# The last 32 rows of w_qkv loaded, centred and multiplied later in a transformer block

**Profiler page.** The page is one execution under the profiler, slowest core; times in us unless marked ns, Lnnn a source line. Parts: engine busy times, 40 slices in busy tenths (PEclk is TensorE's granted clock), DMA queues, the critical chain, the costliest instruction groups (busy, mean ns, idle before and its releaser), DMA issues.

```text
span 123.9 us, 2993 instructions; the slowest of 8 cores (121.9 to 123.9 us)
## 1 busy us (share of the span) xinstructions
PE 110.4 (89%) x900; PEld 74.2 (60%) x900; DVE 82.0 (66%) x198; ACT 73.1 (59%) x127; POOL 42.8 (35%) x68
## 2 busy tenths in 40 slices
PE   3999798888989988797998998999989998999990
PEld 1345556664964423453434255547979997999980
DVE  3518958796985889788699765656657547790042
ACT  0422363436964587767997787878971548465520
POOL 5600140200000221779996337020261650564400
PEclk9999999999999999999999999999999999999998
DMA  2989997008999140000000000000000000020002
GB/s 55 179 230 215 242 207 164 4 0 274 245 248 316 50 150 3 0 8 3 3 0 5 3 1 1 5 0 3 3 5 0 0 5 0 0 95 5 0 0 95
DMA packets 5272, 8.74 MB, mean 71 GB/s; under 512 B 989, under 2 KB 3463, under 8 KB 5258
## 3 DMA queue, kind: packets, MB, share of 16 engines
q1 hardware_dynamic: 4416, 8.04, 24.9%
q10 hardware_dynamic: 842, 0.52, 2.7%
HBM read 7.93 MB, written 0.59 MB: 69 GB/s over the span
## 4 chain that ended last, share of the span: by engine, by line
PE 56%; DVE 16%; issue 10%; DMA 9%; ACT 4%; ACTq 2%; DVEq 1%; POOL 1%; POOLq 0%
DMA wm<-in_L_cond_b_mod 9%; PE ps_a L449 5%; PE ps_a L500 3%; PE ps_d L500 3%; PE ps_c L594 2%; PE ps_c L587 2%; PE ps_c L586 2%; DVE neg_max L1159 2%; PE ps_b L293 2%; PE ps_b L482 2%; PE ps_d L620 2%; PE ps_d L613 2%; PE ps_d L614 2%; PE ps_c L482 2%; PE ps_c L597 1%
## 5 line engine op out<-in xcount | busy, mean ns | idle before, releaser
L1159 DVE TENSOR_REDUCE neg_max<-ps_a 128x2 f32<-128x512 f32 x32 | 21.4, 685 | 4.7 <-PE ps_a L449 4.5
L293 PE MATMUL ps_b<-blank 128*128 128x512 f16 (+1 forms) x75 | 20.6, 420 | 1.9 <-DVE blank L1254 1.9
L1396 POOL TENSOR_TENSOR g_lo<-squares,g_hi 128x256 fp32r<-128x256 f32 x17 | 12.8, 757 | 17.9 <-ACT g_hi L900 17.5
L1399 POOL TENSOR_TENSOR w_lo<-w_raw,w_hi 128x288 fp32r<-128x288 f32 (+1 forms) x15 | 12.7, 879 | 5.8 <-ACT w_hi L883 3.1
L293 PEld LDWEIGHTS ps_b<-blank 128*128 128x128 f16 (+1 forms) x75 | 7.7, 114 | 11.1 <-issue 6.6
L449 PE MATMUL ps_a<-kT,qT 54*128 54x256 f16 x64 | 11.5, 271 | 1.5 <-DVE neg_max L1159 1.4
L868 ACT ACTIVATE probs<-ps_b,score_scale 128x1024 f32<-128x1024 f32 x8 | 8.9, 1111 | 3.7 <-PE ps_b L482 3.7
L1373 POOL TENSOR_TENSOR rstd<-var_eps,neg_half 128x2 f32<-128x2 f32 x4 | 2.8, 692 | 22.4 <-DVE var_eps L1020 22.4
L449 PEld LDWEIGHTS ps_a<-kT,qT 54*128 54x128 f16 x64 | 3.7, 93 | 10.7 <-issue 10.2
L894 ACT ACTIVATE squares<-ps_c,b_cols 128x256 f32<-128x256 f32 x13 | 6.1, 471 | 6.1 <-PE ps_c L597 6.1
L868 ACT ACTIVATE probs<-ps_c,score_scale 128x1024 f32<-128x1024 f32 x8 | 8.9, 1110 | 0.3 <-PE ps_c L482 0.2
(11 more groups left out here) (259 smaller groups left out, 281.0 us busy)
## 6 DMA issues: line engine op xcount, KB each, us to landing
wm<-in_L_cond_w_mod SPq DMA_DIRECT2D x1, 1296.0 KB, 16.9
w_raw<-in_L_cond_w SPq DMA_DIRECT2D x1, 1296.0 KB, 10.9
w_raw<-in_L_cond_w SPq DMA_DIRECT2D x1, 1152.0 KB, 7.1
wq_raw<-in_L_cond_w_qkv SPq DMA_DIRECT2D x3, 288.0 KB, 7.5
wm<-in_L_cond_w_mod SPq DMA_DIRECT2D x1, 648.0 KB
res<-in_x SPq DMA_DIRECT2D x2, 288.0 KB, 11.1
gates<-gates_scratch SPq DMA_DIRECT2D x2, 288.0 KB, 3.5
out_x<-gated SPq DMA_DIRECT2D x4, 144.0 KB, 1.8
```

Of the source, the lines that this page charges most:

```text
L293: pe.matmul(dst[0:cols, 0:BANK], blank[:, 0:cols], blank[:, :], start=True, stop=True)
L1159: dve.tensor_reduce(neg_max[s][:, quad // 2, qt, parity, j:j + 2], ps_a[:, BANK * parity:BANK * (parity + 1)].rearrange("p (j n) -> p j n" ...
L1396: pool.tensor_tensor(g_lo[s][:, m, :], g_full[:, n % G_BUFS, :], g_hi[s][:, m, :].bitcast(F32), ALU.subtract).then_inc(g_lo_kept, 1)
L1399: pool.tensor_tensor(lo, raw, hi.bitcast(F32), ALU.subtract).then_inc(done, 1)
```

**Starting point.**

| what | value |
|---|---|
| time, median of 3 | 125.1 us (124.93 to 125.19) |
| profiled execution | 125.41 us, span 123.9 us |
| busy: PE, DVE, ACT, POOL | 110.4, 82.0, 73.1, 42.8 us |
| granted TensorE clock, 0 to 90 us | 1.00 |
| second tile of w_qkv: VectorE released by its load | 9.08 us, after 2.25 us idle |
| loads, 8 to 12 us | 219 GB/s |
| last rows of w_qkv | 3 loads, 108 KB each on the page (110,592 bytes) |
| first tile's last step of q, k, v ends; second tile's | 23.26 us; 26.02 us |
| transposes of q and k of sequence 0 start | 35.15 us, released by VectorE |

**Computes.**

```python
mod = silu(c) @ w_mod + b_mod                      # (16, 6*288)
sh_msa, sc_msa, g_msa, sh_mlp, sc_mlp, g_mlp = split(mod, 6)
xn = ln(x) * (1 + sc_msa) + sh_msa
q, k, v = heads(xn @ w_qkv + b_qkv)                # (288, 864)
q, k = ln(q, g_q), ln(k, g_k)                      # over the 18 of a head
o = softmax(q @ k.T * 18**-0.5) @ v
x = x + g_msa * (o @ w_proj + b_proj)
x = x + g_mlp * (gelu((ln(x) * (1 + sc_mlp) + sh_mlp) @ w1 + b1) @ w2 + b2)
```

**Change tried.** The four loads of `wq_raw_c` move from ScalarE's queue to SyncE's, behind w_v; the two small loads of g_q and g_k move there too, behind the second sequence. On VectorE the centring of the last rows moves behind the first sequence's low part, and the low part of weight tile 1 moves ahead of the columns. ScalarE's copies of the last rows go behind its modulated x. On TensorE sequence 0 takes the products with low weights before those with low tokens, does steps 0 to 5 of both token tiles and then step 6 of both, and the warm-up blanks are 9 instead of 17, then none instead of 2, 8 instead of 7, and 9 new ones behind the products.

```diff
--- before.py
+++ after.py
@@ -252,7 +252,11 @@
                 sp.dma_start(res[0][:, :, :], x_t[0]).then_inc(x_in[0], 16)
                 sp.dma_start(wm[0:KM, :, 0:2 * HID], wm_rows[:, :, 0:2 * HID]).then_inc(wm_a_in, 16)
                 sp.dma_start(wq_raw[:, :, 2 * HID:], two_tiles(w_qkv)[:, :, 2 * HID:]).then_inc(wv_in, 16)
+                load_last_rows(wq_raw_c, w_qkv, wqc_in)
+                sp.dma_start(wq_raw_c[CB:CK, :], b_qkv.partition_broadcast(2)).then_inc(wqc_in, 16)
                 sp.dma_start(res[1][:, :, :], x_t[1]).then_inc(x_in[1], 16)
+                sp.dma_start(gqk[:, 0, :], g_q.partition_broadcast(P)).then_inc(g_in, 16)
+                sp.dma_start(gqk[:, 1, :], g_k.partition_broadcast(P)).then_inc(g_in, 16)
                 sp.dma_start(wm[0:KM, :, 2 * HID:], wm_rows[:, :, 2 * HID:]).then_inc(wm_b_in, 16)
                 sp.wait_ge(qkv_done, 2)
                 sp.dma_start(w1_raw[:, :, :], two_tiles(w1)).then_inc(w1_in, 16)
@@ -368,7 +372,7 @@
                 def qkv(s, t, first, last):
 
                     tok, dst = qkv_rows(s, t)
-                    order = (0, 1, 2, 3, 4, 5, 6) if s == 0 else (0, 1, 4, 5, 2, 3, 6)
+                    order = (0, 1, 4, 5, 2, 3, 6)
                     for step in order[first:last]:
                         k = step % 2
                         if t == 0 and step < 2:
@@ -622,17 +626,19 @@
                         mm.then_inc(down_done, 1)
 
                 pe.wait_ge(blank_set, 1)
-                keep_warm(17)
+                keep_warm(9)
                 keep_warm(26, ps_b, 3 * SLOT // 2)
                 pe.wait_ge(id_set, 2)
                 pe.wait_ge(dve_set, 2)
                 modulate(0)
-                keep_warm(2, ps_b)
                 turn_x(0)
                 turn_mod(0)
-                keep_warm(7, ps_b)
-                qkv(0, 0, 0, 7)
-                qkv(0, 1, 0, 7)
+                keep_warm(8, ps_b)
+                for t in range(TT):
+                    qkv(0, t, 0, 6)
+                for t in range(TT):
+                    qkv(0, t, 6, 7)
+                keep_warm(9, ps_c)
                 turn_x(1)
                 modulate(1)
                 gate_rows_of()
@@ -900,15 +906,10 @@
                     act.activation(g_hi[s][:, m, :], g_full[:, n % G_BUFS, :], ACT.Copy).then_inc(g_hi_kept, 1)
 
                 act.dma_start(c_in[:, :, :], cond.rearrange("(p k) b -> p k b", k=3)).then_inc(cond_in, 16)
-                for r in range(3):
-                    act.dma_start(wq_raw_c[r * REST:(r + 1) * REST, :], w_qkv[2 * P:HID, :]).then_inc(wqc_in, 16)
-                act.dma_start(wq_raw_c[CB:CK, :], b_qkv.partition_broadcast(2)).then_inc(wqc_in, 16)
                 act.dma_start(wm[KM:KM + 1, 2, :], b_mod.rearrange("(a n) -> a n", a=1)).then_inc(wm_a_in, 16)
                 act.preload_act_table_set("natural_log_exp_and_others")
                 act.wait_ge(cond_in, 16)
                 act.activation(e_T[:, :, :], c_in[:, :, :], ACT.Exp, scale=-1.0).then_inc(silu_e, 1)
-                act.dma_start(gqk[:, 0, :], g_q.partition_broadcast(P)).then_inc(g_in, 16)
-                act.dma_start(gqk[:, 1, :], g_k.partition_broadcast(P)).then_inc(g_in, 16)
 
                 def keep_wq_hi(k):
                     act.wait_ge(centred, k + 1)
@@ -916,9 +917,6 @@
 
                 keep_wq_hi(0)
                 keep_wq_hi(1)
-                act.wait_ge(rest_centred, 1)
-                act.activation(wq_c[:, :, 0:HID], two_halves(wq_raw_c[:, 0:2 * HID]), ACT.Copy).then_inc(wqc_hi_done, 1)
-                act.activation(wq_c[:, :, HID:HALF], two_halves(wq_raw_c[:, 2 * HID:]), ACT.Copy).then_inc(wqc_hi_done, 1)
                 act.dma_start(wp_raw_c[CB:CK, :], b_proj.partition_broadcast(2)).then_inc(wp_in, 16)
                 act.dma_start(b2_all[:, :], b2.partition_broadcast(P)).then_inc(b2_in, 16)
                 act.dma_start(b1_cols[:, :], b1).then_inc(b1_in, 16)
@@ -928,6 +926,9 @@
                     act.activation(wq_hi[:, k, :, HID:HALF], two_halves(wq_raw[:, k, 2 * HID:]), ACT.Copy).then_inc(wv_hi_done, 1)
                 modulated_hi(0, 0, x_thirds, x_turned, X_MARKS, xt_full_kept, xt_hi_kept)
                 modulated_short(0, 0, x_thirds, x_turned, X_MARKS, xc_hi_kept, xc_full_kept)
+                act.wait_ge(rest_centred, 1)
+                act.activation(wq_c[:, :, 0:HID], two_halves(wq_raw_c[:, 0:2 * HID]), ACT.Copy).then_inc(wqc_hi_done, 1)
+                act.activation(wq_c[:, :, HID:HALF], two_halves(wq_raw_c[:, 2 * HID:]), ACT.Copy).then_inc(wqc_hi_done, 1)
                 square(0, 0)
                 keep_raw(0, 0)
                 keep_v(0, 0)
@@ -1266,6 +1267,17 @@
                 dve.tensor_tensor(cT[0:KM, :, 0:SEQ], c_in[:, :, :], e_T[:, :, :], ALU.mult).then_inc(cT_kept, 1)
                 centre(1)
                 moments_of(0, 0, x_in[0], 16)
+                def keep_wq_lo(k):
+                    dve.wait_ge(wq_hi_done, k + 1)
+                    dve.tensor_tensor(wq_lo[:, k, :, 0:HID], two_halves(wq_raw[:, k, 0:2 * HID]), wq_hi[:, k, :, 0:HID].bitcast(F32),
+                                      ALU.subtract).then_inc(wq_lo_done, 1)
+
+                normalise(0, 0, xhat_ready)
+                keep_wq_lo(0)
+                keep_wq_lo(1)
+                set_columns(0)
+                modulated_full(0, 0, x_thirds, x_turned, X_MARKS, xt_hi_kept, xt_full_kept)
+                modulated_tile_lo(0, xt_full_kept, xt_hi_kept, xt_lo_kept)
                 dve.wait_ge(wqc_in, 64)
                 dve.tensor_reduce(head_mean[0:CK, 2, :], heads(wq_raw_c[:, 0:2 * HID]), AX.X, ALU.add).then_inc(rest_mean, 1)
                 dve.wait_ge(rest_mean, 1)
@@ -1274,18 +1286,6 @@
                 dve.wait_ge(rest_mean, 2)
                 dve.tensor_tensor(rest_cols, rest_cols, head_mean[0:CK, 2, :, None].broadcast_to([CK, 2 * NH, HD]),
                                   ALU.subtract).then_inc(rest_centred, 1)
-
-                def keep_wq_lo(k):
-                    dve.wait_ge(wq_hi_done, k + 1)
-                    dve.tensor_tensor(wq_lo[:, k, :, 0:HID], two_halves(wq_raw[:, k, 0:2 * HID]), wq_hi[:, k, :, 0:HID].bitcast(F32),
-                                      ALU.subtract).then_inc(wq_lo_done, 1)
-
-                normalise(0, 0, xhat_ready)
-                keep_wq_lo(0)
-                set_columns(0)
-                modulated_full(0, 0, x_thirds, x_turned, X_MARKS, xt_hi_kept, xt_full_kept)
-                modulated_tile_lo(0, xt_full_kept, xt_hi_kept, xt_lo_kept)
-                keep_wq_lo(1)
                 for n, cols in enumerate((slice(0, HID), slice(HID, HALF))):
                     raw = two_halves(wq_raw_c[LOW_BIAS, 2 * HID * n:2 * HID + HID * n])
                     dve.wait_ge(wqc_hi_done, n + 1)
```

**Predicted.** The prediction took arriving loads, then VectorE, to bound the opening. Columns 2.2 to 2.7 us earlier, less about 2.0 us paid back, left net 0.2 to 0.7 us: 124.6 us, range 123.9 to 125.4.

**Outcome.** Run time went down by 0.66%.

The changed kernel takes 124.42 us (median of 7, 124.05 to 124.5) beside 125.19 us for the kernel before in the same runs (median of 7, 124.93 to 126.26). The ratio is 0.9934, 95% interval 0.9912 to 0.9956, so it is faster by 0.66%, or 0.8 us. The profiled execution has spans of 121.2 to 122.8 us on the eight cores (before: 121.9 to 123.9).

The account below looks back on a forecast made before the run.

Parts of the forecast that it names:

- its own terms: Opening on VectorE: columns 2.2 to 2.7 us earlier, less about 2.0 us more work before the low part of t_c.
- the 0.2 to 0.7 us that it said: Net gain forecast for the opening, up to the end of the low part of t_c, expected to reach the end.
- What bounds the kernel there: Opening: arriving loads first, then VectorE from 17.11 us to the transposes at 35.15 us; its list's gains should reach the end.
- TensorE's new order: TensorE, sequence 0: both tiles done near 23 instead of 26 us, buying nothing more because it then waits for VectorE.
- The start of the modulation: TensorE's modulation product starts at 12.1 to 12.8 instead of 14.47 us; columns set at 14.4 to 14.9 instead of 17.11.
- the 1.5 us that every later load was to gain: Loads: about 331 KB leave the front; at 219 GB/s an estimated 1.5 us on each later load.
- the way that the prediction named against itself: Modulation weights land late, modulation starts only 1.5 us earlier, the 2.0 us paid back win: 125.6 us; slower given 0.19.
- The two blanks behind the modulation: TensorE, between modulation product and columns: two warm-up products gone, worth 0.54 us.
- b_mod's place: Load queue: b_mod, releaser of modulation at 14.47 us behind the last rows of w_qkv, comes second in its queue.
- The blanks: TensorE's opening: eight warm-up products fewer, worth 1.8 us, so TensorE is free at about 12.0 instead of 13.79 us.
- The payback: Before t_c's low part: centring 1.9 us and ScalarE's copy about 0.8 us added, 0.75 us weight low part leaves; about 2.0 more.

**Why the prediction was right, and which of its terms were not.**

**The main cause.** The columns of shift and scale, the first thing VectorE needs from the modulation product, come 1.96 us earlier on the mean core, because that product starts at 11.77 instead of 13.42 us (on the latest core at 12.41 instead of 14.47 us). This takes both the move of the loads and the eight blanks less: with the loads of the last rows, g_q and g_k put back alone the kernel took 126.03 us, with the eight blanks put back alone 126.08 us, both slower than the 125.3 us of the kernel before beside them. But all of this gain is paid back: the centring of the last rows now stands on VectorE between the first tile's low part (`t_lo`) and the low part of `t_c`, and that stretch grew by 2.00 us. With the three centring instructions left out the kernel took 122.42 us, 2.00 us less. What is left of the whole, 0.70 us at the first row maximum of the softmax, is about the size of two stalls that became shorter and that the prediction did not have: 0.41 us on VectorE just before `t_lo` and 0.29 us on ScalarE before the second sequence's `t_hi`.

**How far the right number was luck.** The prediction came to 124.6 us, and 124.42 us were measured. On the mean core its own terms, as measured, give 1.96 us less 2.00 us, which is nothing; the two stalls it left out give the 0.70 us. It had priced a gain that the mean core does not show and left out one of about the same size. On the slowest cores of the two profiled executions its terms give 2.40 less 2.01 us, inside the 0.2 to 0.7 us that it said, and with the two stalls the spans differ by 1.1 us, which is more than the 0.8 us between the times.

**What bounds the kernel there.** The prediction said that first the arriving loads and then VectorE's list bound the opening, and that what the list gains reaches the end. This held: the gain of 0.37 us at the low part of `t_c` is 0.38 us at the root seed 6.8 us later (ScalarE's first estimate of the reciprocal root for q and k), and taking the centring away took 2.00 us off the time.

**TensorE's new order buys nothing.** The prediction said that both tiles done near 23 instead of 26 us is worth nothing. With step 6 of each tile done in its place again, the second tile ended at 25.01 us and the kernel took 124.39 us, the same.

**The start of the modulation.** Said: 12.1 to 12.8 us on the slowest core, and columns 2.2 to 2.7 us earlier. On the slowest core it was 12.41 us and 2.40 us. But this was built from the slowest core of one execution, whose second weight tile was taken up by VectorE at 9.08 us, while the other seven had it at 6.46 to 7.35 us. The term mis-sized is the 1.5 us that every later load was to gain: on the mean core VectorE takes up that tile 0.43 us earlier, and the moments of sequence 0, which follow it and x, start 0.69 us earlier. With modulation only 1.65 us earlier on the mean core, this came close to the way that the prediction named against itself (1.5 us earlier, then a loss).

**The two blanks behind the modulation.** Said: 0.54 us. From the start of modulation to the columns it is 2.30 instead of 2.64 us on most cores, so they were worth 0.34 us.

**b_mod's place.** It was said to gain by coming second in its queue. It no longer holds anything. But alone it was worth nothing measurable: with b_mod second and nine blanks in the kernel before, the time was 125.28 us, ratio 1.0002. The modulation weights were the releaser on all eight cores, and modulation started 0.99 us earlier on the mean core; but the centring, still ahead of the normalisation, waited for b_qkv, x was normalised 0.81 us later, and the columns came only 0.25 us earlier. So the earlier modulation needs an earlier normalisation beside it. What the centring's new place alone buys there was not tried, nor how much of the loads' worth in the changed kernel is the 331 KB and how much b_mod's place.

**The blanks.** Said: TensorE free at about 12.0 us. It was 12.49 us on the slowest core, because the first blanks there were slow for longer (below). Seven of the eight cores now start modulation when their blanks end (before: five, and three waited for b_mod); the eighth waits 0.37 us for the modulation weights.

**The payback.** Said: 2.0 us more from the columns to the low part of `t_c`. The stretch behind `t_lo` grew by 2.00 us, as the terms had it. From the columns on it was 1.59 us more (4.86 to 6.45 us, the same on all cores within 0.02 us), because ahead of `t_lo` VectorE stood 0.17 instead of 0.58 us. The terms had no such saving, and its cause stays open: both kernels with the old VectorE list have the 0.58 us on all eight cores, all six with the changed list have 0.17 us, and no run was made for it.

**What was missed altogether.** ScalarE starts `t_hi` of sequence 1 0.51 instead of 0.80 us after the root seed. That is 0.29 of the 0.70 us on the mean core. With six 4-byte DMA issues put back early in ScalarE's list the 0.80 us came back on all eight cores, and the kernel took 124.64 us.

**What to carry to other kernels.**

Where work is moved from one stage to another on the engine that carries both, the sum is what the first stage gains until its next hold less the moved work, and here the moved work cost 2.0 us beside a gain of 2.0 on the mean core and 2.4 on the slowest. When such a difference is small, a stall of 0.3 or 0.4 us elsewhere decides the sign, so look for waits already met in the lists that the change touches. A row of blanks that covers a load has to be cut when the load comes earlier, or it becomes the hold: eight blanks turned a gain of 0.66% into a loss of 0.67%. Read the start of a stage on all cores and not on the slowest alone, and say which of the two a sum is for.

**What the runs showed of the hardware.**

**A stall that comes and goes with what stands ahead in the list.** ScalarE stood 0.29 us longer between a wait already met and the next instruction, on eight cores alike (0.80 to 0.82 instead of 0.51 or 0.52 us from root seed to `t_hi`), in the kernel before, in that kernel with b_mod second, with the loads back in its queue, and with six tiny DMA issues put in their place. In the four kernels without those six it did not. The Trainium skill, Runtime: NRT & Kernel Launch, section "Instruction fetch mechanics", says that a sequencer's instructions are refilled in blocks of 256 by a DMA queue of its own while the current one runs, and that crossing a block's edge is mostly hidden. No run here shows where such an edge lies, so that this stall is one is a guess; shown is only that it comes with six more DMA issues ahead. VectorE's 0.41 us less ahead of `t_lo`, in the kernels with the changed list, may be of the same kind; this was not tried.

**Two issuing engines, one set of DMA engines.** With the last rows (331 KB) on ScalarE's queue the moments of sequence 0 started at 9.22 us on the mean core, on SyncE's queue behind w_v at 8.36 us, though x itself was issued on SyncE's queue at the same place both times; on seven of the eight cores of the first, x's load was named as the releaser, on none of the second. The Trainium skill, DMA: Bandwidth & Descriptors, section "Issuing engines are not separate DMA queues", says that loads of different issuing engines run on the same 16 DMA engines and interleave. The trace agrees: with other loads in front on the second queue, the work behind x and the second weight tile began 0.86 us later.

**The first blanks are slow for a time that differs by core.** The weight loads of the blanks in the changed kernel's profiled execution (PEld; a new blank begins where one does), core 1:

```profile
3.96 0.15 PEld L297 LDWEIGHTS ps_b<-blank 128*128 128x128 f16 x1 [0.28 <-issue]
4.39 6.02 PEld L297 LDWEIGHTS ps_b<-blank 128*128 128x128 f16 x28 [0.28 <-issue]
```

and core 6:

```profile
7.38 0.20 PEld L297 LDWEIGHTS ps_b<-blank 128*96 128x96 f16 x1 [0.22 <-issue]
7.79 4.22 PEld L297 LDWEIGHTS ps_b<-blank 128*96 128x96 f16 x20 [0.21 <-issue]
```
